# A one-core transformer tower: the convolution as four products of 256 columns for pairs of times, with the work that forms and joins the pairs moved to other places

## The chip, the cores and the metric

The kernel runs on one core of a Trainium2 chip. The core has a matrix engine (TensorE, PE in the profile, with its weight loads PEld), VectorE (DVE), ScalarE (ACT), GpSimd (POOL) and SyncE (SP), whose queue issues most of the DMAs. Each engine works through its own list of instructions in order, and they meet at semaphores. The metric is the device time of one execution, in microseconds (us).

## The reference, cut to what matters

32 sequences of 512 tokens pass a token stage, one attention layer and one linear layer with ternary weights. All of it is computed per sequence:

```
x   = emb[ids] * sqrt(128) + position          # 512 x 128, turned to (128 channels, 512 times)
xc  = conv1d(x, conv_w, kernel 3, causal) + conv_b
y0  = concat(x,  softmax(x over its rows) . spos0)     # 256 x 512
y1  = concat(xc, softmax(xc over its rows) . spos1)    # 256 x 512
h   = concat(y0, y1)                                   # 512 x 512
h   = h + attention(layernorm(h))
h   = h + layernorm(h) @ ternary(weight).T + bias
```

The convolution is, for each time t, xc[t] = W0 x[t-2] + W1 x[t-1] + W2 x[t] with 128x128 matrices W0, W1, W2.

## The kernel before

Every matrix of fp32 data is split into two fp16 halves (`_hi` is the rounded value, `_lo` the rest), and a product is taken as hi.hi + hi.lo + lo.hi: three matmuls for one. A 512x512 product of the attention layer is four output tiles (`split_product`, L590 on: 12 matmuls of 512 columns for a tile).

The sequences are pipelined. In step b TensorE does, in this order (`step`, L782 on): the convolution of sequence g = b+2; four tiles of scores of b, with the first extension of g between the second and third; the linear layer of b-1 (`ffn`, 32 matmuls); the queries of f = b+1, with the second extension of g before the last tile; the attention product of b; the values of f. The order is written out by hand for each engine, in one `step` function per engine; the steps 1 to 26 are a hardware loop whose body is two steps, the others are unrolled. The first sequences are started by a stretch of single instructions (the start), which also merges and splits the weights.

The front part of sequence e = b+3 runs in the same step: VectorE embeds it (`embed`) and turns it in blocks of 32 (`turn_x`), SyncE's queue spills it and moves it (`spill_x`, `move_x`), ScalarE then writes it twice (`store_x`: to the fp16 tile `x_hi` and to the fp32 block of `h`), and VectorE takes the rest (`x_rest`, L1187, to `x_lo`). The convolution reads `x_hi` and `x_lo`, each shifted by 0, 1 and 2 columns: nine matmuls of 512 columns in the bank `fr[0]` (L602 to L604). ScalarE brings the sum out with the bias (`store_conv`, L899). The two extensions of the sequence (L619 to L621) use the same bank after it. VectorE turns the convolution's block (`turn_conv`), SyncE spills and moves it, and the softmax of it (`channel_shift`, `channel_softmax`) feeds the second extension through two transposing DMAs (`turn_sel`, L306 and L309).

SyncE's queue holds, per step, 28 transposing DMAs (for probabilities, normalised rows and softmaxes), the moves and the stores, in one fixed order. Each entry waits for its data, and all behind it wait with it. GpSimd takes the low halves of probabilities and normalised rows, adds the biases and gathers the embedding rows.

## Time and profile before

| | us |
|---|---|
| median of 3 runs (1714.73 to 1716.55) | 1715.31 |
| the profiled execution, device time | 1714.23 |
| its span, first to last instruction | 1712.2 |
| TensorE busy | 1700.7 (99%) |
| VectorE busy | 1245.8 (73%) |
| GpSimd busy | 987.5 (58%) |
| ScalarE busy | 906.8 (53%) |
| mean granted TensorE clock | 0.999 of full speed |

The busy time of TensorE counts matmuls that overlap at their ends, so that "busy" does not mean that each matmul takes its printed duration: the pace of a stream of matmuls is the distance between their starts. The engines other than TensorE have idle time in every step; it costs something only where TensorE waits for them.

### The profile page before, as it was taken

How to read it: one execution, taken by the hardware profiler on the slowest of the kernel's cores; microseconds unless marked ns; L12 is line 12 of the kernel's file. 1: busy time of each engine (PE TensorE's matmuls, PEld its weight loads, DVE VectorE, ACT ScalarE, POOL GpSimd, SP SyncE). 2: the span in 40 equal slices, each digit the busy share in tenths (PEclk: the TensorE clock that was granted, in tenths of full speed). 3: DMA queues.
4: the chain of work that ended last, by engine and by line, in shares of the span. 5: the costliest groups of instructions: out<-in, count | busy, mean ns of one | idle time of the engine just before them, and what ended most of it. 6: DMA issues, size and time to landing. Idle time of an engine off the chain costs nothing.

```text
span 1712.2 us, 28830 instructions
## 1 busy us (share of the span) xinstructions
PE 1700.7 (99%) x7822; PEld 775.6 (45%) x7822; DVE 1245.8 (73%) x2973; ACT 906.8 (53%) x1771; POOL 987.5 (58%) x869
## 2 busy tenths in 40 slices
PE   9999999999999999999999999999999999999999
PEld 4444444444444444444444444444444444444444
DVE  6778776677777777776787777678776677776655
ACT  4455455555555554555555555555565555465533
POOL 3356565656565655565566566565666565655444
PEclk9999999999999999999999999999999999999999
DMA  5245544544544454544445544445445445444434
GB/s 189 58 87 121 131 93 121 123 119 120 129 97 117 116 124 120 123 101 123 112 120 126 125 95 121 119 116 129 114 105 124 114 116 129 104 115 115 90 84 110
DMA packets 551780, 196.54 MB, mean 115 GB/s; under 512 B 491456, under 2 KB 522688, under 8 KB 551744
## 3 DMA queue, kind: packets, MB, share of 16 engines
q1 hardware_dynamic: 547648, 187.71, 45.7%
q0 software_dynamic: 4096, 8.40, 2.2%
q8 instruction: 16, 0.26, 0.1%
q14 instruction: 20, 0.16, 0.0%
HBM read 30.55 MB, written 49.28 MB: 47 GB/s over the span
## 4 chain that ended last, share of the span: by engine, by line
PE 89%; SPq 3%; DVE 3%; issue 2%; ACT 2%; POOL 1%; DMA 1%; POOLq 0%; DVEq 0%; ACTq 0%
PE mm L594 23%; PE mm L592 23%; PE mm L593 23%; PE mm L665 6%; PE mm L666 6%; PE fr L602 1%; PE fr L603 1%; PE fr L604 1%; PE mm L681 1%; PE fr L619 1%; PE fr L620 1%; PE fr L621 1%; SPq L320 1%; SPq L339 1%; SPq L342 0%
## 5 line engine op out<-in xcount | busy, mean ns | idle before, releaser
L495 POOL TENSOR_TENSOR w_sb<-w_sb 128x512 f16<-128x512 f32 x128 | 156.2, 1220 | 207.7 <-ACT w_sb L974 205.8
L502 POOL TENSOR_TENSOR n_lo<-w_sb,n_hi 128x512 f16<-128x512 f32 x128 | 150.6, 1177 | 212.4 <-ACT n_hi L952 211.9
L956 ACT ACTIVATE q_hi<-mm,q_bias 128x512 f16<-128x512 f32 x128 | 87.7, 687 | 234.9 <-PE mm L594 234.9
L967 ACT ACTIVATE w_sb<-mm,s_bias 128x512 f32<-128x512 f32 x128 | 87.7, 685 | 219.3 <-DVE s_bias L1246 219.2
L592 PE MATMUL mm<-nt_hi,q_hi 128*128 128x512 f16 x512 | 194.1, 379 | 2.5 <-DVE v_lo L1233 2.5
L592 PE MATMUL mm<-v_hi,pt_hi 128*128 128x512 f16 x512 | 194.1, 379 | 1.6 <-DMA pt_lo<-w_sb 1.4
L592 PE MATMUL mm<-nt_hi,m_hi 128*128 128x512 f16 x512 | 194.1, 379 | 0.2 <-ACT w_sb L967 0.2
L594 PE MATMUL mm<-nt_hi,q_lo 128*128 128x512 f16 x512 | 194.1, 379 | 0.0
L593 PE MATMUL mm<-nt_lo,m_hi 128*128 128x512 f16 x512 | 194.1, 379 | 0.0
L593 PE MATMUL mm<-v_lo,pt_hi 128*128 128x512 f16 x512 | 194.1, 379 | 0.0
L594 PE MATMUL mm<-v_hi,pt_lo 128*128 128x512 f16 x512 | 194.1, 379 | 0.0
L592 PE MATMUL mm<-vo_hi,nt_hi 128*128 128x512 f16 x512 | 194.1, 379 | 0.0
L593 PE MATMUL mm<-vo_lo,nt_hi 128*128 128x512 f16 x512 | 194.1, 379 | 0.0
L594 PE MATMUL mm<-vo_hi,nt_lo 128*128 128x512 f16 x512 | 194.1, 379 | 0.0
L593 PE MATMUL mm<-nt_lo,q_hi 128*128 128x512 f16 x512 | 194.1, 379 | 0.0
L594 PE MATMUL mm<-nt_hi,m_lo 128*128 128x512 f16 x512 | 194.0, 379 | 0.0
L665 PE MATMUL mm<-tern,n2t_hi 128*128 128x512 f16 x496 | 188.0, 379 | 0.2 <-DMA n2t_lo<-n_lo 0.2
L666 PE MATMUL mm<-tern,n2t_lo 128*128 128x512 f16 x496 | 188.0, 379 | 0.0
L472 POOL DMA_INDIRECT gathered_sb<-in_emb,idx x128 | 136.7, 1068 | 58.4 <-issue 32.4
L1233 DVE TENSOR_TENSOR v_lo<-mm,v_hi 128x512 f16<-128x512 f32 x128 | 82.5, 685 | 114.5 <-ACT v_hi L961 114.5
L488 POOL TENSOR_TENSOR n_lo<-n,n_hi 128x512 f16<-128x512 f32 x124 | 142.0, 1169 | 22.3 <-ACT n_hi L939 22.3
L1227 DVE SCALAR_TENSOR_TENSOR q_lo<-mm,q_bias,q_hi 128x512 f16<-128x512 f32 x128 | 94.8, 748 | 76.9 <-ACT q_hi L956 74.9
(151 smaller groups left out, 3374.2 us busy)
## 6 DMA issues: line engine op xcount, KB each, us to landing
out_h<-res SPq DMA_DIRECT2D x64, 256.0 KB, 2.7
out_h<-w_sb SPq DMA_DIRECT2D x64, 256.0 KB, 2.7
x_turn<-x_blk SPq DMA_DIRECT2D x31, 256.0 KB, 2.6
x_t<-x_turn SPq DMA_DIRECT2D x124, 64.0 KB
conv_turn<-conv_blk SPq DMA_DIRECT2D x29, 256.0 KB, 2.3
conv_t<-conv_turn SPq DMA_DIRECT2D x116, 64.0 KB, 1.9
w_sb<-in_w_qkv SPq DMA_DIRECT2D x8, 256.0 KB, 4.1
gathered_sb<-in_emb,idx POOLq DMA_INDIRECT x128
```

Source lines behind the costliest of these rows:

```text
L472: nc.gpsimd.indirect_dma_start(out=gathered_sb[:, c, :], out_offset=None, in_=emb, in_offset=bass.IndirectOffsetOnAxis(ap=idx[:, c:c + 1], ...
L488: nc.gpsimd.tensor_tensor(out=n_lo[:, j, :], in0=n[:, j, :], in1=n_hi[:, j, :], op=ALU.subtract).then_inc(n_split, 1)
L495: nc.gpsimd.tensor_tensor(out=p_lo[:, j, :], in0=prob[:, j, :], in1=p_hi[:, j, :], op=ALU.subtract).then_inc(p_split, 1)
L502: nc.gpsimd.tensor_tensor(out=n2_lo[:, j, :], in0=n2[:, j, :], in1=n2_hi[:, j, :], op=ALU.subtract).then_inc(n2_split, 1)
L592: nc.tensor.matmul(dst[:, :], a_hi(c), b_hi(c), start=(c == 0), stop=False)
L593: nc.tensor.matmul(dst[:, :], a_hi(c), b_lo(c), start=False, stop=False)
L594: last = nc.tensor.matmul(dst[:, :], a_lo(c), b_hi(c), start=False, stop=(c == NT - 1))
L665: nc.tensor.matmul(dst[:, :], t_hi[:, c, half(j)], tern[:, c, :], start=(c == 0), stop=False)
L666: last = nc.tensor.matmul(dst[:, :], t_lo[:, c, half(j)], tern[:, c, :], start=False, stop=(c == NT - 1))
L956: nc.scalar.activation(q_hi[:, j, :], mm[QUERY_BANK[j]][:, :], ACT.Identity, bias=q_bias[:, j:j + 1]).then_inc(q_high, 1)
L967: nc.scalar.activation(prob[:, j, :], mm[SCORE_BANK[j]][:, :], ACT.Exp, bias=s_bias[:, j:j + 1], scale=SCALE, accum_out=p_sum[:, j:j + 1]) ...
L1227: nc.vector.scalar_tensor_tensor(out=q_lo[:, j, :], in0=mm[QUERY_BANK[j]][:, :], scalar=q_bias[:, j:j + 1], in1=q_hi[:, j, :], op0=ALU.add ...
```

## The change

Two neighbouring times t = 2i and 2i+1 are computed together. With x of the even and odd times, four products of 256 columns replace the three of 512: one of W0 with x[2i-2] - x[2i], one of -W2 with x[2i-1] - x[2i+1], one of (W0+W1+W2)/2 with x[2i-1] + x[2i], and one of (W0-W1+W2)/2 with x[2i] - x[2i-1]. The even time is the first plus the third plus the fourth; the odd time is the second plus the third minus the fourth. In detail:

- VectorE forms the four differences and sums from `h` itself, which now has two zero columns ahead (`form_pairs`: three instructions), ScalarE rounds all four at once (`pair_half`), VectorE takes the rest (`pair_rest`). `x_hi`, `x_lo` and ScalarE's write of `x_hi` go. In a step `form_pairs` stands behind the last statistics of the attention result, `pair_rest` behind the last `ln2_scale`; `x_rest` stood between the third and fourth `add_attention`.
- The convolution writes two banks, `fr[0]` and `fr[1]`. ScalarE brings out the fourth product twice, plus and minus, with the bias (`conv_side`), and VectorE adds the third product to both and then the first two (`join_conv`), which replaces `store_conv`.
- The extensions of sequences from the third on use the bank `fr[2]`, and wait for that bank alone.
- VectorE's `values_rest` (low halves of the values) moves from the end of the even steps to the top of the loop body, and `embed` moves ahead of `turn_conv`.
- SyncE's `move_x` waits for `h_x_ready` and no longer for `x_split`. Start and weights are changed to match.

```diff
@@ TensorE
             def convolution(g):
-                pe.wait_ge(x_split, g + 1)
+                pe.wait_ge(pair_split, g + 1)
                 if not early(g, 1):
-                    pe.wait_ge(h_ext_ready, 2 * g)
-                for k in range(TAPS):
-                    nc.tensor.matmul(fr[0][:, :], conv_w_hi[:, k, :], x_hi[:, k:k + T], start=(k == 0), stop=False)
-                    nc.tensor.matmul(fr[0][:, :], conv_w_hi[:, k, :], x_lo[:, k:k + T], start=False, stop=False)
-                    last = nc.tensor.matmul(fr[0][:, :], conv_w_lo[:, k, :], x_hi[:, k:k + T],
-                                            start=False, stop=(k == TAPS - 1))
+                    pe.wait_ge(h_conv_ready, g)
+                    if early(g, 3):
+                        pe.wait_ge(h_ext_ready, 2 * g)
+                    pe.wait_ge(softpos_step[1], SOFTPOS_STEPS * g - 3)
+                for u in range(4):
+                    dst = fr[u // 2][:, (u % 2) * HALF:(u % 2 + 1) * HALF]
+                    nc.tensor.matmul(dst, conv_u_hi[:, u, :], pair_hi[:, u, :], start=True, stop=False)
+                    nc.tensor.matmul(dst, conv_u_hi[:, u, :], pair_lo[:, u, :], start=False, stop=False)
+                    last = nc.tensor.matmul(dst, conv_u_lo[:, u, :], pair_hi[:, u, :], start=False, stop=True)
                 last.then_inc(conv_ready, 1)
...
@@ ScalarE
             def store_x(g, p):
                 act.wait_ge(x_moved, 64 * g)
-                act.wait_ge(conv_ready, g)
-                nc.scalar.activation(rows(x_hi[:, PAD:]), moved_rows(), ACT.Copy)
...
-            def store_conv(g, p):
+            def pair_half(g):
+                act.wait_ge(pair_ready, 3 * g + 3)
+                if not early(g, 1):
+                    act.wait_ge(conv_ready, g)
+                nc.scalar.activation(pair_hi[:, :, :], pair[:, :, :], ACT.Copy).then_inc(pair_high, 1)
+
+            def conv_side(g):
                 act.wait_ge(conv_ready, g + 1)
...
+                for e in range(2):
+                    nc.scalar.activation(side[:, e, :], fr[1][:, HALF:], ACT.Identity, bias=conv_b_sb[:, :],
+                                         scale=(1.0 - 2.0 * e) / W_UP).then_inc(side_ready, 1)
...
             for j in range(NT):
                 ln1_normalise(0, 0, j)
+            pair_half(1)
...
             query_half(0, 3, 3)
+            store_x(2, 0)
             for j in range(NT):
                 ln1_normalise(1, 1, j)
+            pair_half(2)
             for j in range(NT):
                 n_half(1, j)
-            store_x(2, 0)
...
                 if QV:
                     value_half(f, 0)
+                if FR:
+                    pair_half(e)
                 ln2_normalise(b, p, 3)
...
@@ VectorE
+            def form_pairs(g, p):
                 dve.wait_ge(h_x_ready, g + 1)
...
+                x = h_pad[p]
+                nc.vector.tensor_tensor(out=pair[:, 0:2, :].rearrange("p e i -> p i e"),
+                                        in0=x[:, 0:T].rearrange("p (i e) -> p i e", e=2),
+                                        in1=x[:, PAD:PAD + T].rearrange("p (i e) -> p i e", e=2),
+                                        op=ALU.subtract).then_inc(pair_ready, 1)
+                at_odd = x[:, 1:1 + T].rearrange("p (i e) -> p e i", e=2)
+                nc.vector.tensor_tensor(out=pair[:, 2, :], in0=at_odd[:, 0, :], in1=at_odd[:, 1, :], op=ALU.add
+                                        ).then_inc(pair_ready, 1)
+                nc.vector.tensor_tensor(out=pair[:, 3, :], in0=at_odd[:, 1, :], in1=at_odd[:, 0, :], op=ALU.subtract
+                                        ).then_inc(pair_ready, 1)
+
+            def pair_rest(g):
+                dve.wait_ge(pair_high, g + 1)
...
+                nc.vector.tensor_tensor(out=pair_lo[:, :, :], in0=pair[:, :, :], in1=pair_hi[:, :, :],
+                                        op=ALU.subtract).then_inc(pair_split, 1)
+
+            def join_conv(g, p):
+                dve.wait_ge(side_ready, 2 * g + 2)
+                nc.vector.scalar_tensor_tensor(out=join[:, :, :],
+                                               in0=fr[1][:, 0:HALF].unsqueeze(1).to_broadcast([P, 2, HALF]),
+                                               scalar=1.0 / W_UP, in1=side[:, :, :], op0=ALU.mult, op1=ALU.add
+                                               ).then_inc(join_ready, 1)
+                dve.wait_ge(join_ready, g + 1)
+                nc.vector.scalar_tensor_tensor(out=h[p][:, CONV_BLK, :].rearrange("p (i e) -> p i e", e=2),
+                                               in0=fr[0][:, :].rearrange("p (e i) -> p i e", e=2), scalar=1.0 / W_UP,
+                                               in1=join[:, :, :].rearrange("p e i -> p i e"), op0=ALU.mult,
+                                               op1=ALU.add).then_inc(h_conv_ready, 1)
+                dve.wait_ge(h_conv_ready, g + 1)
...
-                if TW and G:
-                    dve.wait_ge(h_conv_ready, g + 1)
-                    turn_conv(g, p)
                 if FR:
                     embed(e)
+                if TW and G:
+                    join_conv(g, p)
+                    turn_conv(g, p)
...
-                if FR:
-                    x_rest(e)
                 add_attention(b, p, 3)
                 ln2_scale(b, 2)
                 ln2_stats(b, p, 3)
-                if QV:
-                    value_rest(f, 0)
+                if FR:
+                    form_pairs(e, 1 - p)
                 ln2_scale(b, 3)
-                if QV:
-                    value_rest(f, 1)
-                    value_rest(f, 2)
-                    value_rest(f, 3)
-
-            step(0, 0, G=False, tiles=(1, 2, 3, 0))
+                if FR:
+                    pair_rest(e)
+                if V:
+                    values_rest(f)
+            step(0, 0, G=False, V=False, tiles=(1, 2, 3, 0))
             with dve.Fori(0, (LAST - FIRST + 1) // 2) as k:
+                values_rest(2 * k + 1)
                 step(2 * k + 1, 1)
-                step(2 * k + 2, 0)
+                step(2 * k + 2, 0, V=False)
+            values_rest(LAST + 1)
```

Three places in VectorE's order carry the steps below. The first is the end of the attention part of an even step, from the statistics of the third attention tile (`mv<-stats`) on; `rstd<-mv,rstd` is the first scale of layer norm 2. Before:

```order
L1266 BN_AGGR mv<-stats 128x2
L1187 TENSOR_TENSOR x_lo<-x_t,x_hi 128x512
L1256 SCALAR_TENSOR_TENSOR w_sb<-mm,p_rcp,w_sb 128x512
L1271 REGISTER_ALU
L1272 ISA
L1273 TENSOR_SCALAR rstd<-mv,rstd 128x1
```

And now, from the statistics of the fourth tile on:

```order
L1337 BN_AGGR mv<-stats 128x2
L1231 TENSOR_TENSOR pair<-h 128x256x2
L1236 TENSOR_TENSOR pair<-h 128x256
L1238 TENSOR_TENSOR pair<-h 128x256
L1342 REGISTER_ALU
L1343 ISA
L1344 TENSOR_SCALAR rstd<-mv,rstd 128x1
```

The subtraction that stood ahead of the fourth `add_attention` is gone, and three instructions stand one tile later, ahead of the last scale.

The second place is the passage from one step to the next in the loop body, on VectorE: the last scale of layer norm 2, the values' low halves (`v_lo`), the turned convolution (`conv_blk`), the embedding (`xe`) and the first maximum of the scores (`s_max`). Before:

```order
L1279 TENSOR_SCALAR rstd<-mv,rstd 128x1
L1233 TENSOR_TENSOR v_lo<-mm,v_hi 128x512 x3
L1139 ISA
L1140 STREAM_TRANSPOSE conv_blk<-h 128x4x4x32
L1119 ISA
L1126 SCALAR_TENSOR_TENSOR xe<-gathered_sb,pos_sb 128x512
L1241 TENSOR_REDUCE s_max<-mm 128x1
```

Now:

```order
L1350 TENSOR_SCALAR rstd<-mv,rstd 128x1
L1245 TENSOR_TENSOR pair_lo<-pair,pair_hi 128x1024
L1304 TENSOR_TENSOR v_lo<-mm,v_hi 128x512 x4
L1158 ISA
L1165 SCALAR_TENSOR_TENSOR xe<-gathered_sb,pos_sb 128x512
L1249 ISA
L1250 SCALAR_TENSOR_TENSOR join<-fr,side 128x512
L1255 SCALAR_TENSOR_TENSOR h<-fr,join 128x512
L1178 ISA
L1179 STREAM_TRANSPOSE conv_blk<-h 128x4x4x32
L1312 TENSOR_REDUCE s_max<-mm 128x1
```

All four `v_lo` stand together behind `pair_lo`, and the two joining instructions stand ahead of `conv_blk` and of the first maximum.

The third place is in the start, on VectorE, between the statistics of sequence 0 (`mv<-stats`, layer norm 1) and the softmax sum of sequence 1 (`ch_sum`). Before:

```order
L1197 BN_AGGR mv<-stats 128x2 x4
L1187 TENSOR_TENSOR x_lo<-x_t,x_hi 128x512
L1204 SCALAR_TENSOR_TENSOR rstd<-mv,rstd 128x4
L1207 SCALAR_TENSOR_TENSOR rstd<-rstd 128x4
L1210 SCALAR_TENSOR_TENSOR rstd<-rstd 128x4
L1213 SCALAR_TENSOR_TENSOR rstd<-mv,rstd 128x4
L1290 TENSOR_TENSOR vo_lo<-mm,vo_hi 128x512
L1177 TENSOR_REDUCE ch_sum<-chan 128x4
```

Now:

```order
L1268 BN_AGGR mv<-stats 128x2 x4
L1275 SCALAR_TENSOR_TENSOR rstd<-mv,rstd 128x4
L1278 SCALAR_TENSOR_TENSOR rstd<-rstd 128x4
L1281 SCALAR_TENSOR_TENSOR rstd<-rstd 128x4
L1284 SCALAR_TENSOR_TENSOR rstd<-mv,rstd 128x4
L1231 TENSOR_TENSOR pair<-h 128x256x2
L1236 TENSOR_TENSOR pair<-h 128x256
L1238 TENSOR_TENSOR pair<-h 128x256
L1361 TENSOR_TENSOR vo_lo<-mm,vo_hi 128x512
L1245 TENSOR_TENSOR pair_lo<-pair,pair_hi 128x1024
L1216 TENSOR_REDUCE ch_sum<-chan 128x4
```

The fp16 rest that the convolution of sequence 1 waits for was ready ahead of the scales of sequence 0, and is now made behind them, with a ScalarE copy between `pair` and `pair_lo`.

## Rows read from the trace of the kernel before

**Rows 1.** Page, part 1: busy time and share of each engine.
```profile
PE 1700.7 (99%) x7822; PEld 775.6 (45%) x7822; DVE 1245.8 (73%) x2973; ACT 906.8 (53%) x1771; POOL 987.5 (58%) x869
```
**Rows 2.** Waits of TensorE, whole span: us in total, times, longest.
```profile
PE mm L592 <- DVE v_lo L1233: 2.5, 1, 2.5
...
PE fr L619 <- DMA sel_t_lo<-sel_n_lo: 1.3, 1, 1.3
```
**Rows 3.** Windows: PE, PEld, DVE, ACT, POOL busy, PEclk (0.50, 1.00), DMA.
```profile
47.00:48.00 1.00, 1.00 (x4) 0.52 (x3) 1.00 (x4) 0.00 (x0) 0.00 (x0) 0.50 0.00 0
289.00:342.00 53.00, 53.00 (x247) 24.03 (x246) 39.79 (x97) 28.25 (x56) 32.57 (x29) 1.00 0.50 121
```
**Rows 4.** Timeline of TensorE around two convolutions: start, duration, line, count.
```profile
335.79 0.38 PE L602 MATMUL fr<-x_hi,conv_w_hi 128*128 128x512 f16 x1
...
337.74 0.38 PE L592 MATMUL mm<-nt_hi,q_hi 128*128 128x512 f16 x1
...
387.38 0.38 PE L602 MATMUL fr<-x_hi,conv_w_hi 128*128 128x512 f16 x1
```
**Rows 5.** Timeline of TensorE in the start: short fp32 matmuls in a row.
```profile
40.74 0.60 PE L724 MATMUL mm<-ident,n 128*128 128x128 f32 x4
41.18 0.95 PE L729 MATMUL fr<-b_qkv_sb,w_sb 128*128 128x1 f32 x8
```
**Rows 6.** Lines by form, weight loads of the convolution: busy us, mean ns.
```profile
L602 PEld LDWEIGHTS fr<-x_hi,conv_w_hi 128*128 128x128 f16 x96 | 9.4, 98 | 11.6 <-issue 0.5
```
**Rows 7.** Lines and source: VectorE and ScalarE instructions like the new ones.
```profile
L1187 DVE TENSOR_TENSOR x_lo<-x_t,x_hi x31: 692/693/1677, 35.0 to 1566.2; 128x512 f16<-128x512 f32 x31
L1393 DVE SCALAR_TENSOR_TENSOR tern<-w_sb,wscale,pt_hi 128x2048 f16<-128x2048 f32 x1 | 2.3, 2335 | 0.0
L1227 DVE SCALAR_TENSOR_TENSOR q_lo<-mm,q_bias,q_hi 128x512 f16<-128x512 f32 x128 | 94.8, 748 | 76.9 <-ACT q_hi L956 74.9 <-issue 1.1
L985 ACT ACTIVATE spos_hi<-spos_sb 128x256 f16<-128x256 f32 x1 | 0.4, 401 | 0.0
L892 ACT ACTIVATE x_hi<-x_t 128x512 f16<-128x512 f32 x31 | 19.5, 629 | 1.1 <-DMA x_t<-x_turn 1.1
```
**Rows 8.** Timeline of VectorE in steps 4 and 5: start, duration, idle before.
```profile
303.12 2.70 DVE L1285 SCALAR_TENSOR_TENSOR w_sb<-mm,wscale,w_sb 128x512 f32<-128x512 f32 x4
...
328.05 1.19 DVE L1187 TENSOR_TENSOR x_lo<-x_t,x_hi 128x512 f16<-128x512 f32 x1 [2.23 <-ACT h L895]
...
336.80 1.89 DVE L1233 TENSOR_TENSOR v_lo<-mm,v_hi 128x512 f16<-128x512 f32 x3 [2.03 <-ACT v_hi L961]
...
339.41 1.11 DVE L1126 SCALAR_TENSOR_TENSOR xe<-gathered_sb,pos_sb 128x512 f32<-128x512 f32 x1
340.62 0.69 DVE L1241 TENSOR_REDUCE s_max<-mm 128x1 f32<-128x512 f32 x1
```
**Rows 9.** Timeline of SyncE's queue and TensorE, same steps; source L309: landing.
```profile
307.78 1.19 SPq L309 DMA_TRANSPOSE sel_t_lo<-sel_n_lo  x1
311.83 0.38 PE L619 MATMUL fr<-sel_t_hi,spos_hi 128*128 128x512 f16 x1
...
358.65 1.20 SPq L309 DMA_TRANSPOSE sel_t_lo<-sel_n_lo  x1
DMA to landing us min/median/max: 2.4/2.4/3.6
```
**Rows 10.** Timeline of the start: TensorE, ScalarE and VectorE.
```profile
17.36 0.38 PE L602 MATMUL fr<-x_hi,conv_w_hi 128*128 128x512 f16 x1
33.79 0.63 ACT L892 ACTIVATE x_hi<-x_t 128x512 f16<-128x512 f32 x1 [1.05 <-DMA x_t<-x_turn]
36.77 2.93 ACT L932 ACTIVATE n<-h,rstd 128x512 f32<-128x512 f32 x4 [0.40 <-DVE rstd L1213]
38.80 0.38 PE L602 MATMUL fr<-x_hi,conv_w_hi 128*128 128x512 f16 x1
78.06 1.38 DVE L1187 TENSOR_TENSOR x_lo<-x_t,x_hi 128x512 f16<-128x512 f32 x1 [6.11 <-ACT h L895]
```

More of the change, by code:

```diff
@@ L20 @@
 TAPS = 3
+HALF = T // 2
 LN_EPS = 1e-5
@@ L110, in lm_tower @@
         sel_t_lo = [sb(f"sel_t_lo{w}", [P, NT, P], F16) for w in range(2)]
-        x_hi = sb("x_hi", [P, PAD + T], F16)
-        x_lo = sb("x_lo", [P, PAD + T], F16)
-        h = [sb(f"h{p}", [P, NT, T]) for p in range(2)]
+        h_pad = [sb(f"h{p}", [P, PAD + NT * T]) for p in range(2)]
+        h = [t[:, PAD:].rearrange("p (j t) -> p j t", j=NT) for t in h_pad]
+        pair = sb("pair", [P, 4, HALF])
+        pair_hi = sb("pair_hi", [P, 4, HALF], F16)
+        pair_lo = sb("pair_lo", [P, 4, HALF], F16)
+        side = sb("side", [P, 2, HALF])
+        join = sb("join", [P, 2, HALF])
         res = [sb("res0", [P, NT, T]), w_sb[:, 2 * NT:3 * NT, :]]
@@ L986, in _ @@
             act.wait_ge(first_x_turned, 1)
-            nc.scalar.activation(x_hi[:, PAD:], fr[1][:, :], ACT.Copy)
             nc.scalar.activation(h[0][:, X_BLK, :], fr[1][:, :], ACT.Copy).then_inc(h_x_ready, 1)
+            pair_half(0)
             channel_exp(0, 0)
             sel_half(0, 0)
-            store_conv(0, 0)
+            conv_side(0)
             merged_half(m_hi, 0, 0)
@@ L1011, in _ @@
             sel_half(1, 0)
-            store_conv(1, 1)
+            conv_side(1)
             for j in range(NT):
@@ L1183, in channel_softmax @@
                                                op0=ALU.mult, op1=ALU.mult).then_inc(softpos_step[w], 1)
-            def x_rest(g):
+            def form_pairs(g, p):
                 dve.wait_ge(h_x_ready, g + 1)
-                nc.vector.tensor_tensor(out=rows(x_lo[:, PAD:]), in0=moved_rows(), in1=rows(x_hi[:, PAD:]),
-                                        op=ALU.subtract).then_inc(x_split, 1)
+                if early(g, 2):
+                    dve.wait_ge(pads_zeroed, 2)
+                if not early(g, 1):
+                    dve.wait_ge(pair_high, g)
+                x = h_pad[p]
[8 more added lines that the diff above has]
+                                        ).then_inc(pair_ready, 1)
@@ L1308, in _ @@
             channel_shift(0, 0)
-            dve.wait_ge(h_x_ready, 1)
-            nc.vector.tensor_tensor(out=x_lo[:, PAD:], in0=fr[1][:, :], in1=x_hi[:, PAD:],
-                                    op=ALU.subtract).then_inc(x_split, 1)
+            form_pairs(0, 0)
+            pair_rest(0)
             channel_softmax(0, 0)
             ln1_stats(0, X_BLK)
-            dve.wait_ge(h_conv_ready, 1)
+            join_conv(0, 0)
             ln1_stats(0, CONV_BLK)
@@ L1334, in _ @@
             ln1_finish_stats(0)
-            x_rest(1)
             ln1_scale(0)
+            form_pairs(1, 1)
             merged_rest(vo_lo, vo_hi, 1, NT)
+            pair_rest(1)
             channel_softmax(1, 0)
@@ L1386, in _ @@
             ln1_scale(1)
-            x_rest(2)
+            form_pairs(2, 0)
             dve.wait_ge(tern_step, 3)
@@ L1395, in _, with values_rest, step @@
                                            ).then_inc(tern_ready, 1)
-            for place in range(1, NT):
+            pair_rest(2)
+            for place in range(NT):
                 value_rest(0, (1, 0, 2, 3)[place], place)
-            def step(b, p, G=True, QV=True, TW=True, FR=True, tiles=range(NT)):
+            def values_rest(f):
+                for j in range(NT):
+                    value_rest(f, j)
+            def step(b, p, G=True, QV=True, V=True, TW=True, FR=True, tiles=range(NT)):
                 f, g, e, o = b + 1, b + 2, b + 3, 1 - p
-                if TW and G:
-                    dve.wait_ge(h_conv_ready, g + 1)
-                    turn_conv(g, p)
                 if FR:
                     embed(e)
+                if TW and G:
+                    join_conv(g, p)
+                    turn_conv(g, p)
                 if TW and not G:
-                    dve.wait_ge(h_conv_ready, g + 1)
+                    join_conv(g, p)
                     ln1_stats(p, X_BLK)
```

80 lines of the change are left out of this document (52 added, 28 removed).

## The prediction

> **What bounds the kernel now.** I read the engine summary first: TensorE is busy for 1700.7 of 1712.2 us, VectorE for 1245.8, ScalarE for 906.8, GpSimd for 987.5 [rows 1]. That is an average, so the waits come next. TensorE's largest, in the whole span, is one of 2.5 for `v_lo`, and one of 1.3 for `sel_t_lo` follows two places below [rows 2], each a single event outside the steady steps. In the steady stretch from 289 to 342, TensorE is busy for all 53.00 us at a granted clock of 1.00 (the 2.4 GHz level), with VectorE at 39.79, ScalarE at 28.25 and GpSimd at 32.57 [rows 3]. So in steady state TensorE sets the time, and a matmul taken from it is worth its pace, as long as what feeds TensorE keeps up with a shorter step. Two suspects must be checked for that: VectorE, which gets more work, and SyncE's queue.
>
> The pace of TensorE is the distance between starts, not the printed 0.38. The convolution's nine matmuls start at 335.79 and the next product at 337.74: 1.95 us, 0.2165 each [rows 4]. A step has 239 such matmuls (9 convolution, 6 extension, 4 x 48 in the attention layer, 32 linear): and the next convolution starts at 387.38 [rows 4], 51.59 later: 0.2159 for each with nothing lost between.
>
> **The convolution itself.** Nine of 512 columns become twelve of 256. Columns fall from 4608 to 3072. Half of the pace of 0.2159 is 0.108; at 2.4 GHz and a column a cycle 512 columns are 0.2133, so some 2.5 ns of it may be fixed for each matmul, and a 256-column one is 0.107 + 0.0025 = 0.109. What could lift this is its weight load: 98 ns each [rows 6], which starts with the matmul ahead of it, so it is covered if it is shorter than 0.109; it is, barely. Nearest rows: four fp32 transposes of 128 columns with a load each go from 40.74 to 41.18, 0.11 apiece, and eight one-column products, which are nothing but loads, last 0.95 to the end of the last, 0.12 apiece at most [rows 5]. So 0.108 to 0.112, and I take 0.109: 12 x 0.109 = 1.31, a gain of 1.95 - 1.31 = 0.64 (0.60 to 0.65) for a sequence. For 29 steps, 1 to 29, I count 0.635 x 29 = **18.4**; the three convolutions before step 1 are in the start's term.
>
> **What is added on VectorE and ScalarE in a step.** Nothing here costs time unless TensorE comes to wait, so the terms are to be set against spare time.
> - VectorE gains `form_pairs`, `pair_rest` and `join_conv`, and loses `x_rest`. A 512-column operation with both inputs in SBUF is 0.692 alone and up to 1.677 beside GpSimd [rows 7]. One of 2048 takes 2.335 [rows 7], so 1024 about 1.2; with one input in PSUM 512 columns take 0.748 [rows 7]. `form_pairs` (512 + 256 + 256) is 1.5, up to 3.4; `pair_rest` 1.2, up to 3.35; the join 1.5. Together 4.2, less `x_rest`'s 0.7 to 1.2 [rows 7, 8]: some 3.2 on top of about 39 in 51.
> - ScalarE loses `x_hi` (0.629) and `store_conv` (about 0.69), and gains `pair_half` (0.401 for 256 columns and 0.629 for 512 [rows 7], so 1.05 for 1024) and two of 0.40: +0.5.
>
> First chain, before the convolution. `x_rest` waited 2.23 for ScalarE's `h` and ran from 328.05, in front of the last `add_attention` [rows 8], so it held that back to 329.2. Without it, that `add_attention` and its statistics go at once, and `form_pairs` runs from about 328.9 to 330.4, `pair_half` to 331.7, `pair_rest` to 333. The convolution starts at 335.79 [rows 4]: 2.8 to spare. At the longest durations (3.4 + 1.26 + 3.35 in place of 1.5 + 1.05 + 1.2) it is 4.2 longer, and TensorE waits 1.4.
>
> Second chain, after it. `v_lo` ended at 338.69 and `xe` began at 339.41 [rows 8]. Counting from the convolution's start C: all four `v_lo` by C+1.5 (`v_hi` of the last tile decides), `xe` (1.11) to C+2.6, the convolution's end C+1.31, `side` to C+2.3, two joins to C+4.3, `conv_blk` (0.7) to C+5.0, and then the first `s_max`, which now stands at 340.62, C+4.83 [rows 8]. The convolution is 0.64 shorter, so against TensorE's program the scores' softmax is 0.8 later. The linear layer that uses its buffers has room: its last VectorE instruction of this kind, `add_ffn`, ends at 305.8 from a start at 303.12 [rows 8], and the products that need its bank start later by 2 to 4. So 0.8 is covered. `turn_conv` is 1 later too; its DMA chain feeds the second extension one step on and is regulated by SyncE's queue.
>
> The extension bank takes away a wait for the convolution's store, which came 4 us ahead of its use: worth nothing. The rotated loop takes the values out of the end of a body: at the back edge the gap from `v_lo`'s end (338.69) to the next instruction was under 0.1 and off TensorE's path: nothing.
>
> **SyncE's queue.** It holds most of a step's DMAs in one order, and a round of it, from the second `sel_t_lo` issue to the next, went from 307.78 to 358.65: 50.87 [rows 9]. TensorE's new period is 51.59 - 0.64 = 50.95. It fits by a tenth. The landing is 2.4 after the issue [rows 9], so 310.18 against a use at 311.83: 1.65 to spare in this step, the tightest place that I found. The round also contains waits for data that move with TensorE, so 50.87 is not its floor; and `move_x` loses a wait. I take no cost; rivals A and B price the other case.
>
> One observation speaks against the change. A VectorE operation with two SBUF inputs ran 0.692 alone and 1.677 at its longest [rows 7], always beside GpSimd work. The Trainium skill (SBUF — State Buffer, section "Who interferes with whom") says that such an instruction and a GpSimd one that reads SBUF exclude each other, whoever issues first. By it the four new pair instructions also hold up GpSimd's low halves, and the transposes behind them; the durations above agree with it.
>
> **The start.** Here the new chain is longer and nothing covers it. Convolution 0 ran at 17.36 [rows 10]; three pair instructions, one copy and one rest in place of one copy and one rest make it 18.7, and side and join (0.8 + 1.5 for `store_conv`'s 0.69) put what follows it 2.3 behind. The second sequence's `store_x` (33.79) and the four normalisations (36.77, 2.93 long) [rows 10] move by 2.5 to 3. `pair_half(1)` stands behind the normalisations: 42.2 to 43.2, `pair_rest` to 44.5, where convolution 1 started at 38.80 [rows 10]: +5.7, less the 0.64 it saves, 5.1. The join adds 0.9: +6.0. Some is given back: the `v_lo` wait of 2.5 [rows 2] goes, since TensorE comes later, and `x_rest` no longer waits 6.11 there [rows 10], because the third `store_x` stands earlier; with convolution 2's gain the loss is 2.9. The join ahead of the first softmax puts 1.5 back, convolution 3's first pair 0.6, and the half clock (0.50 at 47 to 48 [rows 3]), which falls after the one-column products, and the first steps' `sel_t_lo` 0.5 each: **+6.0**. Ends: 0 (each step covered by the weight products of TensorE, and nothing is lost) and +10 (nothing is given back).
>
> **Sum.** 1714.2 - 18.4 + 6.0 = 1701.8 for an execution like the profiled one (span 1712.2 and 2.0 around it). The median of the runs is 1715.3, 1.1 above it: **1703**. The forecast's own range is 1694 to 1708.
>
> **Rivals.**
> A. SyncE's queue becomes part of the bound: a round takes 0.1 to 0.5 more than 50.87, through the longer pair operations. At 0.3 the period is 51.17 and the loss 29 x 0.22 = 6.4: 1709. For: the margin of 0.08. Against: the spare of 1.65 must be used up first, and the queue waits for data within its round.
> B. The same queue goes past the old period. GpSimd's low halves of the normalised rows come late, because the four new two-input operations stand across them, and each transposing DMA behind them stands too. The kernel is slower where 29 x (50.87 + d - 51.59) + 6 is over 0, from d = 0.5; with d = 1, 29 x 0.28 + 6 = +14: 1729. For it: operations of 1.677 [rows 7]. Against it: GpSimd has 32.57 busy of 53 [rows 3].
> C. The pairs come late in each step: the two-input operations of the chain before the convolution at their longest and ScalarE's `pair_half` queued behind `v_hi`, 4.2 longer plus some 0.7. TensorE waits 2.1 each step: 29 x (2.1 - 0.64) + 6 = +48 if every step does it, and 1737 if half do. Decides from a wait of 0.43 a step.
> D. The start costs nothing: 1703 - 6 = 1697. For it: TensorE has independent weight products there; against it, the waits that I followed.
> E. The loads are not covered at 256 columns: each costs its 98 ns beside the 0.108, 12 x 0.206 = 2.47 in place of 1.95, +0.52 a sequence: 29 x 0.52 + 6 = +21, 1736. The trace contradicts it: a pace of 0.2165 with a load of 98 ns in each [rows 4, 6]. The Trainium skill (TensorE: Matmul & The Clock Gate, section "Part 3: Packing small matmuls — row/col tiling") says in a list that a load overlaps matmuls in flight only if its row group differs, which would make this rival; the pace speaks against that rule here.
>
> **Chances.** The forecast 0.66, A 0.13, B 0.08, C 0.05, D 0.07, E 0.01. A difference of 0.2%, 3.4 us, is about what a measurement of this kernel can tell: the bounds are 1711.9 and 1718.7. Faster: forecast 0.65, A 0.07, D 0.07, C's mild part 0.01: 0.80. Same: A 0.06, B 0.02, forecast's upper end 0.01: 0.09. Slower: B 0.06, C 0.04, E 0.01: 0.11. For the range, 1695 holds D's greater part and the forecast; 1714 takes in A and the start's +10 with the slow pace; beyond are B, C and E.
>
> **What the new profile would show.** Twelve starts 0.109 apart, 1.31 from the convolution's first to the next product. No wait of TensorE for `pair_lo` in the loop (else C); `sel_t_lo` among its waits in many steps means A or B. The first `s_max` at C+5. Convolution 1 at about 44.5, the `v_lo` wait gone. A period of 50.95 shows the steady term alone, and what is left of the difference is the start. I am wrong if the period is over 51.2, or if the first 200 us lose under 3 or over 10.

## The result and the profile after

The changed kernel takes 1703.71 us (median of 4 runs, 1701.39 to 1705.53) against 1715.42: a ratio of 0.9933, 95% interval 0.9921 to 0.9946. The forecast was 1703, range 1695 to 1714. The profiled execution is the slowest of the four, 1705.53; beside the one of before (1714.23) it gains 8.7, the medians 11.7.

The engine summary of the changed kernel, to be set beside [rows 1]:

```profile
PE 1687.9 (99%) x7918; PEld 791.0 (46%) x7918; DVE 1349.0 (79%) x3138; ACT 931.0 (55%) x1805; POOL 963.8 (57%) x869
```

VectorE has 103 us more work, ScalarE 24, TensorE 13 less. The waits of TensorE (total, times, longest), beside [rows 2]:

```profile
PE fr L626 <- DVE pair_lo L1245: 5.4, 3, 2.4
PE mm L610 <- DMA pt_lo<-w_sb: 1.7, 1, 1.7
...
PE fr L654 <- DVE h L1255: 1.2, 1, 1.2
...
PE fr L645 <- DMA sel_t_lo<-sel_n_lo: 1.0, 2, 0.6
```

The `v_lo` wait is gone, and three for `pair_lo` have come, 1.40 at 19.9, 2.44 at 44.6 and 1.53 at 138.2, ahead of convolutions 0, 1 and 3. From there on TensorE waits once in the loop, 0.57 for `sel_t_lo` at 1388. The convolution, as TensorE's timeline shows it, beside [rows 4]:

```profile
341.98 0.27 PE L626 MATMUL fr<-pair_hi,conv_u_hi 128*128 128x256 f16 x1
342.08 0.27 PE L627 MATMUL fr<-pair_lo,conv_u_hi 128*128 128x256 f16 x1
...
343.29 0.38 PE L610 MATMUL mm<-nt_hi,q_hi 128*128 128x512 f16 x1
...
392.93 0.27 PE L626 MATMUL fr<-pair_hi,conv_u_hi 128*128 128x256 f16 x1
```

343.29 - 341.98 = 1.31 for twelve, 0.109 each, and the next convolution comes 50.95 later: both as forecast, to the hundredth. Each of the twelve has a weight load of its own, such as this group (busy time, then mean of one in ns):

```profile
L627 PEld LDWEIGHTS fr<-pair_lo,conv_u_hi 128*128 128x128 f16 x128 | 12.6, 99 | 4.6
```

The new instructions (duration in ns: least, median, most), beside [rows 7]:

```profile
L1231 DVE TENSOR_TENSOR pair<-h x32: 1050/1056/1161, 15.8 to 1558.6; 128x512 f32<-128x512 f32 x32
L1236 DVE TENSOR_TENSOR pair<-h x32: 408/1396/1403, 16.7 to 1559.5; 128x256 f32<-128x256 f32 x32
L1238 DVE TENSOR_TENSOR pair<-h x32: 408/412/431, 17.0 to 1560.8; 128x256 f32<-128x256 f32 x32
L1245 DVE TENSOR_TENSOR pair_lo<-pair,pair_hi x32: 1224/1225/2177, 18.5 to 1562.3; 128x1024 f16<-128x1024 f32 x32
L1250 DVE SCALAR_TENSOR_TENSOR join<-fr,side x32: 676/690/693, 22.7 to 1567.9; 128x512 f32<-128x512 f32 x32
L924 ACT ACTIVATE pair_hi<-pair x32: 1042/1056/1057, 17.5 to 1561.2; 128x1024 f16<-128x1024 f32 x32
```

`pair_half`, `pair_rest` and the join are what the nearest rows gave. `form_pairs` is 2.9, not 1.5. Its first instruction takes 1.05 at the least, also in the start, where no GpSimd instruction runs beside it; 0.69 had been taken for it. Most of the rest is the middle one: 0.41 at the least, in the start, and 1.40 in the median. It starts at 437.64 (below), just after GpSimd's:

```profile
437.60 1.16 POOL L520 TENSOR_TENSOR n_lo<-w_sb,n_hi 128x512 f16<-128x512 f32 x1 [1.77 <-ACT n_hi L984]
```

This is the exclusion that the prediction took from the Trainium skill (SBUF — State Buffer, section "Who interferes with whom"), on VectorE's side: nearly all of GpSimd's 1.16 is added, 0.9 to 1.0 in each of the 29 instances from 133 us on. The chain held: `pair_lo` was ready 2.16 ahead of the convolution in the median step (2.8 forecast).

What was not forecast is in VectorE's timeline at the passage from an even to an odd step, where the loop goes back to its top:

```profile
437.64 1.40 DVE L1236 TENSOR_TENSOR pair<-h 128x256 f32<-128x256 f32 x1
...
440.49 1.22 DVE L1245 TENSOR_TENSOR pair_lo<-pair,pair_hi 128x1024 f16<-128x1024 f32 x1
444.22 2.48 DVE L1304 TENSOR_TENSOR v_lo<-mm,v_hi 128x512 f16<-128x512 f32 x4 [2.51 <-issue]
446.62 0.77 DVE L1165 SCALAR_TENSOR_TENSOR xe<-gathered_sb,pos_sb 128x512 f32<-128x512 f32 x1
```

2.51 us in which VectorE waits for nothing that the profile shows. It is so at every passage (30.8 in 12 waits), and not at the end of odd steps, inside the body. Between the trace's record of the branch and VectorE's next one in program order lie 3.4 to 3.8 us in each of the twelve passages at which the branch is taken; in the kernel before it was 0.32 to 0.36. Odd steps therefore have the joined tile 1.07 later than even ones (4.87 and 3.80 from the start of the convolution to its end, in the median). After the convolutions at 341.98 (odd) and 392.93 (even), VectorE's timeline has it at:

```profile
346.14 0.70 DVE L1255 SCALAR_TENSOR_TENSOR h<-fr,join 128x512 f32<-128x512 f32 x1
...
396.04 0.70 DVE L1255 SCALAR_TENSOR_TENSOR h<-fr,join 128x512 f32<-128x512 f32 x1
```

The first `s_max` comes 4.57 after the convolution's start in even steps and 5.63 in odd ones; 5 was forecast.

The start, in TensorE's timeline and a window of its clock (the columns of [rows 3]), beside [rows 10]:

```profile
19.91 0.27 PE L626 MATMUL fr<-pair_hi,conv_u_hi 128*128 128x256 f16 x1 [1.40 <-DVE pair_lo L1245]
...
35.08 7.03 PE L707 MATMUL mm<-w_sb 128*128 128x512 f32 x16
44.55 0.28 PE L626 MATMUL fr<-pair_hi,conv_u_hi 128*128 128x256 f16 x1 [2.44 <-DVE pair_lo L1245]
```
```profile
45.10:62.10 17.00, 17.00 (x75) 14.80 (x73) 11.96 (x19) 4.86 (x9) 1.16 (x1) 0.50 0.08 15
```

Convolution 1 starts at 44.55; 44.5 was forecast. But the granted clock is then 0.50 (the 1.2 GHz level) for 17.07 us, where the kernel before had 3.41: (17.07 - 3.41) / 2 = 6.8 of TensorE time, and the term said 0.5.

This is one execution of each. Of most other executions the mean granted clock is on record, to a thousandth (of some 1700 us that is 3.4 at half clock). If all that is missing from 1 was spent at 0.50, the kernel before had 6.0 us of it on average (57 executions, those with its loop shifted among them, 0 to 14), and kernels with the start of the changed one 13.1 (38 executions, 7 to 21). So the half clock costs (13.1 - 6.0) / 2 = 3.5 us on average; 6.8 is a draw from the upper end.

### The profile page after: what moved, and what is told of

It is laid out like the page before. It is cut to its first block, busy times and chain, and to the rows that moved or that the text cites. A ratio compares the mean times of both kernels' runs of the same rounds, so it can differ in the third digit from the quotient of the medians.

```text
span 1703.5 us, 29357 instructions
## 1 busy us (share of the span) xinstructions
PE 1687.9 (99%) x7918; PEld 791.0 (46%) x7918; DVE 1349.0 (79%) x3138; ACT 931.0 (55%) x1805; POOL 963.8 (57%) x869
## 4 chain that ended last, share of the span: by engine, by line
PE 91%; DVE 3%; ACT 2%; issue 1%; SPq 1%; DMA 1%; POOL 0%; DVEq 0%; ACTq 0%
PE mm L612 24%; PE mm L611 24%; PE mm L610 24%; PE mm L691 6%; PE mm L692 6%; PE fr L626 1%; PE fr L628 1%; PE fr L627 1%; PE fr L645 1%; PE fr L646 1%; PE fr L647 1%; DVE junk L1292 0%; PE fr L754 0%; DMA gathered_sb<-in_emb,idx 0%; ACT w_sb L977 0%
## 5 line engine op out<-in xcount | busy, mean ns | idle before, releaser
L1304 DVE TENSOR_TENSOR v_lo<-mm,v_hi 128x512 f16<-128x512 f32 x128 | 82.8, 685 | 53.4 <-issue 30.8
```

## The experiments

In each, times are medians, the kernel before being run beside it (1714.8 to 1717.7), and ratios are to that.

**The pairs of sequence 1 early.**

```
-            ln1_scale(0)
             form_pairs(1, 1)
+            ln1_scale(0)
+            pair_rest(1)
             merged_rest(vo_lo, vo_hi, 1, NT)
-            pair_rest(1)
@@ ScalarE
+            pair_half(1)
             for j in range(NT):
                 ln1_normalise(0, 0, j)
-            pair_half(1)
```

> Edit: in the start alone, the three pair instructions of sequence 1 stand ahead of the first scale of layer norm 1 on VectorE, its copy ahead of the four normalisations on ScalarE, and its rest ahead of vo_lo. Theory 1 (TensorE's idle time of 2.4 us ahead of convolution 1, at 42.1 to 44.55, brings the long stretch at half clock, 45.08 to 62.14 = 17.07 us, against 3.41 in the kernel before): convolution 1 starts near 42.0, the wait is gone, the stretch shrinks towards 3.4 us; 2.5 from the wait and up to (17.07 - 3.41)/2 = 6.8 from the clock are saved, less up to 1.9 that the steps at 180 to 235 lose again to sel_t_lo as in the kernel before: about 1697 to 1699 against 1703.7. Theory 2 (the one-column fp32 products behind it bring the stretch, whatever the wait): the stretch stays near 17, only the wait is saved: about 1701. Theory 3 (the wait is covered elsewhere, since sel_t_lo sets the first steps): 1703 to 1704, no change.

Measured 1700.01, ratio 0.9916 (0.9903 to 0.9930), which overlaps the changed kernel's interval and lies between the times of theories 1 and 2. Convolution 1 starts at 41.25 without a wait. The half clock lasts 6.83 us, and another 3.41 come at 108.87: 10.2 in place of 17.1, at an unchanged number of one-column products. At convolution 2 the kernel is 7.2 ahead. Then it loses 3.1 in four odd steps of 51.7 (TensorE's wait, one of the five being in the start):

```profile
PE fr L645 <- DMA sel_t_lo<-sel_n_lo: 2.8, 5, 0.6
```

So four odd steps miss `sel_t_lo`, where the changed kernel missed it in one. Theory 1's last clause had such a loss, but at 180 to 235 and not in the loop; that the shorter start brings it is not shown.

**Work in the wait.**

```
             value_out_merge(3)
+            for _ in range(10):
+                nc.tensor.matmul(fr[2][:, :], conv_u_hi[:, 0, :], conv_u_hi as 512 columns, start=True, stop=True)
             convolution(1)
```

> Edit: ten matmuls of 512 columns that nothing reads stand ahead of convolution 1, so that TensorE works through its wait there (10 x 0.216 = 2.16 of the 2.4 us); nothing else is changed, and convolution 1 starts no earlier. Theory 1 (the idle time brings the half clock): the stretch at half clock shrinks from 17 to about 3 to 5 us and the kernel gains 5 to 7 us: 1697 to 1699. Theory 2 (the one-column products bring it): a stretch of 13 to 17 us remains, and the time stays at 1702.5 to 1704.5.

1701.24, ratio 0.9930 (0.9917 to 0.9944): the median is 2.5 lower, but in time it is not told apart from the changed kernel. In the profile convolution 1 starts at 43.91, and the half clock lasts 6.83, with 3.41 more at 111.26. From convolution 1 to convolution 2 it takes 43.1 in place of 47.6.

One profile can't carry this. The kernel called shifted below, whose start does the same work as the changed kernel's, with the wait unfilled, also had 10.24 at half clock in its profile, as much as this one and the early pairs. A window of the start in the four profiles (changed, shifted, early pairs, work in the wait):

```profile
36.00:62.00 26.00, 23.56 (x93) 17.61 (x92) 17.52 (x35) 11.62 (x21) 1.16 (x1) 0.67 0.08 16
36.00:62.00 26.00, 22.82 (x98) 15.20 (x97) 19.57 (x38) 12.75 (x23) 1.67 (x2) 0.80 0.12 30
36.00:62.00 26.00, 25.07 (x110) 16.34 (x109) 22.91 (x44) 12.65 (x23) 2.31 (x2) 0.87 0.09 23
36.00:62.00 26.00, 25.40 (x112) 16.34 (x111) 21.12 (x42) 12.25 (x22) 1.16 (x1) 0.87 0.09 24
```

The granted clocks of all executions say more: 9.5 us at half clock on average in the ten of these two kernels (7 to 14), against 13.1 in the 38 with the wait. Without that idle time there is less of it, by 3.6 us, which is 1.8 of time. But 9.5 is still above the 6.0 of the kernel before, so the wait is not the only cause, and the others are not found.

**The values at the end of the step.** The rotation alone is undone.

```
-            step(0, 0, G=False, V=False, ...)
+            step(0, 0, G=False, ...)
-                values_rest(2 * k + 1)
                 step(2 * k + 1, 1)
-                step(2 * k + 2, 0, V=False)
-            values_rest(LAST + 1)
+                step(2 * k + 2, 0)
```

> Edit: the values' low halves stand again at the end of each even step, not at the top of the loop body; all else as in the changed kernel. In the profile of the changed kernel VectorE stands for 2.5 us between pair_lo and the first v_lo at each of the 13 back edges (30.8 us of 'issue' before v_lo in all), which makes conv_blk and the first maximum about 1.05 later in odd steps. Theory 1 (the back edge now falls where VectorE has nothing queued, but behind it TensorE still has spare time): v_lo's issue idle goes, odd steps look like even ones or the stall moves to the next instruction; the only wait it can save is the one of 0.7 for sel_t_lo at 1388: 1702.5 to 1704. Rival (the rotation earns its place: with the back edge ahead of the embedding the join comes later and sel_t_lo is missed in odd steps, where its spare is 0.6 us): 13 waits of 0.3 to 1 us, 1708 to 1716.

1713.22, ratio 0.9990 (0.9981 to 0.9999): without the rotation nearly the whole gain is gone. The rival is right in its size; the stall has moved behind `v_lo` (VectorE's timeline, then TensorE's waits):

```profile
444.75 0.69 DVE L1304 TENSOR_TENSOR v_lo<-mm,v_hi 128x512 f16<-128x512 f32 x1 [1.07 <-ACT v_hi L993]
448.54 0.69 DVE L1165 SCALAR_TENSOR_TENSOR xe<-gathered_sb,pos_sb 128x512 f32<-128x512 f32 x1 [3.09 <-issue]
```
```profile
PE fr L645 <- DMA sel_t_lo<-sel_n_lo: 9.7, 13, 1.1
```

The branch is as slow as with the rotation, but now it comes after the wait for the last `v_hi`, not over it, and the join is another 1.4 later. Whether the order or the branch is the cause, this run can't tell.

**Four products of twelve.**

```
+                    if not early(g, 3):
+                        last = (the product of conv_u_hi and pair_hi alone)
+                        continue
```

> Leaves out part of the computation: from sequence 3 on the convolution takes only the four products of the high halves (4 matmuls of 256 columns for 12), so a step of TensorE is 8 x 0.109 = 0.87 shorter, 50.08. It asks what bounds the steps next. Theory 1 (TensorE alone sets the step; SyncE's queue waits for data and has no floor near 50.9): the period falls to 50.08 and the time to 1703.7 - 29 x 0.87 = 1678.5. Theory 2 (a round of SyncE's queue, 50.87 in the kernel before, is its floor): the period stays at 50.8 to 50.95, waits for sel_t_lo of 0.7 to 0.9 appear in each step, and the time is 1700 to 1704. In between, a period of 50.4 would put the queue's floor there: 1688.

1688.55, ratio 0.9849 (0.9829 to 0.9869). Even steps 50.08 but for the first of the loop (51.63), odd ones 50.3 to 51.8 but for the last, with 14 waits for `sel_t_lo` (8.7 in all). Between the theories: there is a limit, but, from the first branch on, in odd steps alone, those behind the slow branch.

**The loop shifted in VectorE's program.** Instructions of the loop's pass that ended fast lay at places 223 to 539 (before), those that ended slow at 250 to 581 and 254 to 584 (changed, and with the values at the end); the records of the traces, counted, give the same places to within three.

```
+            for k in range(100):
+                nc.vector.memset(idle[:, k:k + 1], 0.0)
             dve.wait_ge(consts_ready, 3)
             dve.wait_ge(tower_loaded, 80)
```

> Edit: a hundred one-column memsets that nothing reads stand first on VectorE, where it waits 8.9 us for b_qkv anyway; nothing else is changed, so the loop's instructions only lie a hundred places later in VectorE's program. What is asked: VectorE's branch back to the top of its loop takes 0.32 us in every pass of the kernel before (317 instructions a pass, the first at place 223) and 3.4 to 4.1 us in every pass of the changed one (332, first at place 250). Theory P (it is a matter of where the loop lies: the top is no longer held when the branch comes, and the shift brings it back): the branch takes 0.3, v_lo's issue idle of 30.8 goes, odd steps have the 1.2 to 1.4 us of spare for sel_t_lo that even ones have; in time only the wait of 0.7 at 1388 goes: 1702 to 1704. Rival L (a matter of length: over some 320 instructions do not fit): the branch stays at 3.5 and the time at 1703.7. The Trainium skill (Runtime: NRT & Kernel Launch, section 'Instruction fetch mechanics') says that instructions come in blocks of 256, that two blocks are held, and that a taken branch to a place outside them waits for a fetch; by it theory P holds, if some 190 to 230 instructions lie ahead of the program's own.

1701.43, ratio 0.9913 (0.9899 to 0.9926). The branch takes 0.30 to 0.35 in twelve passes, and the passage reads:

```profile
439.84 1.22 DVE L1246 TENSOR_TENSOR pair_lo<-pair,pair_hi 128x1024 f16<-128x1024 f32 x1 [0.25 <-ACT pair_hi L925]
440.99 2.00 DVE L1305 TENSOR_TENSOR v_lo<-mm,v_hi 128x512 f16<-128x512 f32 x3
444.06 0.69 DVE L1305 TENSOR_TENSOR v_lo<-mm,v_hi 128x512 f16<-128x512 f32 x1 [1.08 <-ACT v_hi L994]
444.67 0.74 DVE L1166 SCALAR_TENSOR_TENSOR xe<-gathered_sb,pos_sb 128x512 f32<-128x512 f32 x1
```

A pass of the same 332 instructions, only a hundred places on: theory P, and length is out. Odd steps are like even ones: the joined tile comes at 3.88 and 3.81. One step is longer, 52.12 with a wait of 1.0 for `sel_t_lo`, but it lies ahead of the first branch. The intervals overlap, so in time it is not told apart from the changed kernel.

**The same, with the values at the end.** Both edits together.

> Edit: the same hundred memsets, and the values' low halves again at the end of each even step. With the slow branch this order took 1713.2 against 1703.7. Theory P (the rotation is worth its 9.5 us only because the branch is slow): the branch takes 0.3, the 12 waits of 0.6 to 1.4 for sel_t_lo in odd steps go, 1702 to 1704.5. Rival R (the order itself delays the join, whatever the branch): 1710 to 1713.

1701.82, ratio 0.9915 (0.9902 to 0.9929). One wait of 0.4 for `sel_t_lo` is left of thirteen. So the rotation's 9.5 us are the slow branch's: where the branch is fast it is worth nothing that the runs can tell (1701.43 with it), as predicted, and where it is slow it saves the change.

**The kernel before, shifted by fifty.**

> Edit: the kernel before with fifty one-column memsets first on VectorE, under its wait for b_qkv; its loop then starts at place 273. Theory P (where the loop lies decides, and by the two cases seen a shift of fifty puts it across): its branch takes 3 to 4 us in every pass, ahead of conv_blk, so the convolution's turn and the softmax behind it are 3.2 us later in odd steps; against the spare of 1.1 to 3.5 for sel_t_lo there that is 0 to 2 us in each of 13 passes: 1717 to 1735. Rival L (length decides): the branch stays at 0.32 and the time at 1714.8.

1715.75, ratio 1.0001 (0.9992 to 1.0011). The branch now takes 2.8 to 3.5 in each pass:

```profile
337.98 1.89 DVE L1234 TENSOR_TENSOR v_lo<-mm,v_hi 128x512 f16<-128x512 f32 x3 [2.03 <-ACT v_hi L962]
342.71 0.71 DVE L1141 STREAM_TRANSPOSE conv_blk<-h 128x512 uint32<-128x512 uint32 x1 [2.85 <-issue]
```

Theory P again, from the other side; but my price was wrong: after the first steps of the loop (two waits for `sel_t_lo`, 2.7 together) the old kernel swallows the stall. By the timelines of SyncE and TensorE, the `sel_t_lo` of the second extension is issued 3.9 us ahead of its use in the odd steps here (median; 4.8 in the kernel before). In the changed kernel that is 3.3 (4.3 when shifted), and 2.9 with the values at the end, where TensorE waits. So the slow branch takes about one us from each kernel, and the old one had more to spare.

**Four products, shifted.**

> Leaves out part of the computation, as four_products did (4 of 12 matmuls from sequence 3 on), now with the hundred memsets. There, even steps took 50.08 and odd ones 50.5 to 51.8, and the odd ones had the slow branch. Theory (the branch alone made the odd steps long; SyncE's queue has room for 50.08): every step 50.08, no waits for sel_t_lo: 1701.4 - 29 x 0.87 = 1676. Rival (a round of the queue has its floor between 50.1 and 50.9, as rivals A and B of the prediction have it): steps of 50.3 to 50.8 on average with waits for sel_t_lo of 0.2 to 0.7 in most: 1682 to 1697.

1680.00, ratio 0.9793 (0.9778 to 0.9808). Every step is 50.08, odd or even, from convolution 5 to 30; three waits for `sel_t_lo` in the whole span, 1.9 together. SyncE's queue follows a step of 50.08, so the round of 50.87 [rows 9] was no floor, and the rivals A and B of the prediction had no ground. Of the 4 above the forecast of 1676, two longer steps are 1.8 (51.23 from convolution 4 to 5 and 50.76 in the last); the rest is probably the half clock, 17.07 and 3.41 in the profiled execution, where shifted had 10.24 in all.

**One bank for convolution and extensions.** Shifted.

```
-            return fr[0] if early(g, 2) else fr[2]
+            return fr[0]
...
```

> Edit: the changed kernel with the hundred memsets, and all extensions back in the bank fr[0], behind the joined tile of the convolution and ahead of the next convolution, as in the kernel before. Theory (the bank of its own takes away a wait that had been over for long): the joined tile is there 2.6 us ahead of the extension, so no wait appears: 1700.5 to 1703, as with fr[2] (1701.4). Rival (two joins stand between the convolution and the extension where one copy stood, and the bank pays for that): waits of up to 1 us in a step, 1708 to 1725.

TensorE's waits for the bank change with it. 1702.71, ratio 0.9928 (0.9915 to 0.9942), with one wait of 0.4 for `sel_t_lo`, in the start, and every step of the loop 50.95: the bank is worth nothing that the runs can tell, as predicted.

**A better start.** Shifted, with the early pairs.

```
             key_query_merge(2)
+            key_query_merge(3, (0, 1))
             convolution(0)
-            key_query_merge(3, (0, 1))
+            key_query_merge(3, (2, 3))
             conv_transpose(0, 0)
-            key_query_merge(3, (2, 3))
```

> Edit: the same hundred memsets, the pairs of sequence 1 early (1700.0 by itself), and in TensorE's start half of the fourth merge tile ahead of convolution 0 and half behind it, where it waited 1.55 for pair_lo and 1.15 for the joined tile. Theory P: the five odd steps of 51.7 that the early pairs brought go back to 50.95 (-3.8) and convolution 0's waits give another 1 to 2.5: 1693.5 to 1696. Rival (SyncE's queue is what makes sel_t_lo late once the start is shorter, whatever the branch): 1697.5 to 1700.

1698.21, ratio 0.9897 (0.9882 to 0.9912): every step of the loop 50.95, as theory P has it (the odd steps that it mends were four, not five). Convolution 1 came 0.35 sooner than with the early pairs alone, not 1 to 2.5: the merge tiles that were moved had been covering a later wait, 1.04 for `sel_t_lo` at 25.18. This is faster than the changed kernel (the intervals do not meet), by some 5 to 6 us.

**The one-column products early.** Shifted, early pairs; the sixteen products of the query bias stand ahead of convolution 0 and of the first turned tile.

> Edit: the changed kernel with the hundred memsets and the early pairs, and the sixteen one-column products of the query bias taken out from between the four turned normalised tiles (at 47 to 57, in the stretch at half clock) and put ahead of convolution 0 and of the first turned convolution, where TensorE waited 1.55 and 1.15. Theory 2 of the half clock (the one-column products keep it low): no stretch at half clock, or one of 3.4 us, remains around 45 to 62, and with it and the 2.7 of waits filled the time is 1694 to 1696.5 (best so far 1698.2 with 6.83 at half clock). Theory 1 (only idle time matters): the turned tiles, now without the products between them, wait for one another, so the stretch stays at 7 to 14 us: 1698 to 1701.

1698.34, ratio 0.9904 (0.9889 to 0.9919). The half clock still lasts 6.83 (48.95 to 55.78). But what stood there now waits:

```profile
PE mm L761 <- DVE nt_lo L1434: 2.6, 1, 2.6
PE fr L646 <- DVE h L1257: 2.0, 1, 2.0
```

So the clock falls without these products too, behind 2.6 us of idle time that end at 47.11. One-column products are not ruled out by it: eight others, which stay, run at 47.57, between that wait and the fall.

**The sum over the weights late.** The better start, with VectorE's `wsum` moved behind these places.

> Edit: best_start_shifted, and VectorE's sum over the linear layer's weights (wsum, 2.28 us) moved from behind the softmax of sequence 1 to behind the statistics of its first extension, where VectorE waits 1.2 us anyway. In best_start_shifted TensorE waits 0.9 for nt_lo, which stood behind that sum, and then about 0.4 for the joined tile; the granted clock falls to 0.50 from 48.3 to 55.1. Theory 1 (idle time brings the half clock): without these two waits the stretch goes or is 3.4 us; 1.3 from the waits and 1.7 to 3.4 from the clock are saved: 1693.5 to 1696.5 against 1698.2. Theory 2 (the one-column products bring it): the stretch stays at 6.8, and 1696.5 to 1697.5 is left. Rival (the sum is late for what needs it, the scale of the ternary weights): 1698 to 1700.

1699.01, ratio 0.9897 (0.9881 to 0.9914), the same ratio as the better start: 3.41 at half clock from 51.18, but 3.41 more from 109.2, and one step of 51.7. The wait for `nt_lo` is gone, but those for `sel_t_lo` are 2.6 in three where they were 1.4 in two.

## Why the prediction was right, and where it was not

The steady term was right: 0.109 a matmul, 0.64 a step, 50.95, no wait for the pairs from convolution 4 on. Rival E is refuted: 98 to 99 ns of load fit under 0.109, and with it falls, for these matmuls, the rule that the prediction cited from the Trainium skill (TensorE: Matmul & The Clock Gate, section "Part 3: Packing small matmuls — row/col tiling"). Rival C did not come, though `form_pairs` took nearly twice its estimate; its 1737 for half of the steps should have been 1733 (14.5 x 2.1 - 18.4 + 6 = 18). Rival D did not come either: the start did cost about 6. The extension's bank was worth nothing, as said.

Three terms were wrong, and in the sum they nearly cancel.

The first is the rotated loop at "nothing: the gap was under 0.1". I took the old passage for the price of any passage. The branch was fast there because of where the loop lay in VectorE's program; the added instructions moved and lengthened it, to where it costs 3.5. That makes the joined tile 1.07 us later in every odd step, and the rotation, which I had priced at zero, is what kept it under TensorE's spare in all but one: 1713.2 without it, 1701.8 without it where the branch is fast. In the changed kernel itself the two together cost 0.7. The Trainium skill (Runtime: NRT & Kernel Launch, section "Instruction fetch mechanics") says that most engines hold two blocks of 256 instructions, and that a taken branch to a place outside them has to wait for a fetch. The runs agree: fast at places 223 to 539 and 350 to 681, slow at 250 to 581, 254 to 584 and 273 to 589, as if blocks ended between 273 and 350 and between 539 and 581, 256 apart. How many instructions lie ahead of the program's own no run shows, and no profile shows the fetch itself.

The second is the half clock at +0.5; it was 3.5 on average. Convolution 1 came within 0.05 us of its forecast, in part by luck, since convolution 0 was 1.2 late (19.91 for 18.7) and the seven profiles with this start have convolution 1 at 43.6 to 45.6. What the wait ahead of it does to the clock was not seen. In the profiled execution there are 17.07 us at half speed. From convolution 1's end (+5.9 beside the kernel before) to the extension behind it (75.94 against 64.28 by the two timelines, +11.7) that is 5.8. It varies: the seven profiles show 10.2 to 20.5 in all at half clock, up to 5 us of time; the runs of the changed kernel lie 4.1 apart.

The third is "the first steps' `sel_t_lo` +0.5". In the kernel before, the two steps from convolution 3 (127.56) to convolution 5 (232.62) were 52.0 and 53.1 long, 1.9 over the 51.59 of the others, with the wait of 1.3 for `sel_t_lo` [rows 2] in the second; the changed kernel's are 50.96 and 50.95. So in the profiled execution the start cost is 10.6 at convolution 3, less 1.9: 8.7, where +6.0 was forecast. The 10.6 is over the 10 that the prediction gave as a sign of being wrong, in the execution with the half clock above the average. By medians about 6 is left for the start (1715.4 - 18.4 + 6.0 + 0.7 for the wait at 1388 = 1703.7). Against the forecast terms that is some 3 more for the half clock, 0.9 more for the pairs of convolution 3 (1.5 for 0.6) and 2.4 less for the first steps. The sum was within its bounds, and its landing on 1703 owes something to errors of opposite sign.

Rivals A and B were refuted in their mechanism: `sel_t_lo` is what comes late in the loop when anything does, but because VectorE's join in odd steps is late, not because the queue is full. Why it is late in some executions' first steps, ahead of any branch, stays open.

## What to carry to other kernels

When code is added to a hardware loop, look at the engine's "issue" idle at the back edge before pricing anything in the step: the branch may change from 0.3 to 3.5 us by place alone, and some instructions ahead of the loop may mend it for nothing. A wait of a few us of TensorE in the start is dearer than itself: here 2.4 us came with 3.6 more at half clock on average, another 1.8 of time. One profile can mislead there; compare the granted clocks of many runs. And a sum that comes out right is worth testing term by term.

## What the hardware showed unexpectedly

A taken branch on VectorE: 0.30 to 0.36 us, or 2.8 to 4.0, by the loop's place. A VectorE subtraction or addition of 256 columns with two SBUF inputs: 0.41 alone, 1.40 when it starts 0.04 behind a GpSimd instruction of 1.16. TensorE's clock at 0.50 for 13.1 us of an execution on average, with a wait of some 2.4 in the start (17.07 in the profile of the changed kernel), and for 9.5 where that wait was removed or filled with ten matmuls that nothing reads.
